# Linear attention and a local transformer: the last group's denominators by two transfers, and statistics moved to the projection's end

**Profiler page.** The page is one execution under the profiler, slowest core; times in us unless marked ns, Lnnn a source line. Parts: engine busy times, 40 slices in busy tenths (PEclk is TensorE's granted clock), DMA queues, the critical chain, the costliest instruction groups (busy, mean ns, idle before and its releaser), DMA issues.

```text
span 3473.6 us, 96643 instructions
## 1 busy us (share of the span) xinstructions
PE 3330.0 (96%) x36960; PEld 2498.5 (72%) x36960; DVE 2736.3 (79%) x8256; ACT 2518.9 (73%) x5629; POOL 1536.3 (44%) x1547
## 2 busy tenths in 40 slices
PE   7898889887799999999999999999999999999999
PEld 4555545554588787788788788888788888888887
DVE  4767777777688888888888888888888888888886
ACT  5667776666577777777777777777777777777775
POOL 4444444444444444444444444444444444444443
PEclk9999999999899999999999999999999999999999
DMA  6756676654422222222222222222222222222211
GB/s 159 174 128 139 126 154 144 141 100 87 134 63 62 73 66 62 73 67 62 73 66 62 73 67 62 73 66 62 73 68 62 72 67 62 72 69 62 71 45 43
DMA packets 289965, 293.94 MB, mean 85 GB/s; under 512 B 40960, under 2 KB 221536, under 8 KB 288992
## 3 DMA queue, kind: packets, MB, share of 16 engines
q1 hardware_dynamic: 289504, 287.74, 34.7%
HBM read 104.89 MB, written 58.73 MB: 47 GB/s over the span
## 4 chain that ended last, share of the span: by engine, by line
PE 73%; DVE 1%; POOL 0%; ACT 0%; issue 0%; DMA 0%; SPq 0%; DVEq 0%; POOLq 0%
PE f_ps L1575 19%; PE f_ps L1683 16%; PE f_ps L1695 10%; PE f_ps L1660 6%; PE f_ps L1639 4%; PE f_ps L1580 3%; PE f_ps L1602 3%; PE f_ps L1620 3%; PE f_ps L1649 2%; PE f_ps L1609 2%; PE f_ps L1688 2%; PE f_ps L1624 2%; PE f_ps L1667 1%; PE f_ps L1561 0%; ACT pr L1491 0%
## 5 line engine op out<-in xcount | busy, mean ns | idle before, releaser
L1246 POOL TENSOR_TENSOR turned<-qk,rot 128x256 f32<-128x256 f32 x512 | 405.4, 813 | 1250.5 <-ACT qk L1458 1235.4
L1575 PE MATMUL f_ps<-wqkv_s,hT 128*128 128x512 f32 x1536 | 707.2, 596 | 8.9 <-DMA hT<-xnT_dram 5.5
L1683 PEld LDWEIGHTS f_ps<-hnT,w_s 128*128 128x128 f32 x5120 | 591.7, 192 | 63.0 <-issue 59.8
L1326 DVE CUSTOM_DVE_ANT_0 pr<-f_ps,masks_s 128x192 f32<-128x192 f32 x1024 | 326.4, 355 | 360.7 <-PE f_ps L1609 358.7
L1683 PE MATMUL f_ps<-hnT,w_s 128*128 128x128 f32 x5120 | 592.5, 275 | 2.5 <-DVE hnT L1383 2.5
L1491 ACT ACTIVATE pr<-pr,nmax,rnorm 128x192 f32<-128x192 f32 x1024 | 545.0, 535 | 44.4 <-DVE nmax L1333 44.4
L1575 PEld LDWEIGHTS f_ps<-wqkv_s,hT 128*128 128x128 f32 x1536 | 276.9, 191 | 273.6 <-issue 186.7
L1343 DVE TENSOR_SCALAR pr<-pr,rsum 128x192 f32<-128x192 f32 x1024 | 445.4, 497 | 9.0
L1695 PE MATMUL f_ps<-w_s,act_u 128*128 128x256 f32 x1536 | 352.7, 379 | 0.0
L687 ACT ACTIVATE weights<-t_ps,four_s 128x1024 f32<-128x1024 f32 x320 | 326.4, 1132 | 26.1 <-PE t_ps L843 26.1
L1253 POOL TENSOR_TENSOR rnorm<-ssq,f_mhalf 128x8 f32<-128x8 f32 x128 | 255.7, 1998 | 163.9 <-DVE ssq L1303 163.9
(11 more groups left out here) (151 smaller groups left out, 6873.5 us busy)
## 6 DMA issues: line engine op xcount, KB each, us to landing
vw<-vw SPq DMA_DIRECT2D x628, 128.0 KB, 2.5
qkT<-parts_dram SPq DMA_DIRECT2D x384, 128.0 KB, 5.7
kT<-kT SPq DMA_DIRECT2D x124, 256.0 KB, 2.7
parts_dram<-shared SPq DMA_DIRECT2D x64, 384.0 KB, 3.1
xnT_dram<-xnT SPq DMA_DIRECT2D x8, 1025.0 KB, 5.4
xs<-x_dram SPq DMA_DIRECT2D x8, 1024.0 KB, 7.4
xn_dram<-xn SPq DMA_DIRECT2D x8, 1024.0 KB, 5.0
attn_dram<-ao SPq DMA_DIRECT2D x8, 1024.0 KB, 9.6
```

The lines of the kernel that those rows point to most:

```text
L1246: g.tensor_tensor(turned[:, heads, f], qk[:, heads, z], sines, ALU.mult).then_inc(done, 1)
L1326: last = v.tensor_tensor_reduce(out=chances(h), in0=ps[:, SCORES[p], k * 256:k * 256 + BAND], in1=mask_of(it)[:, HALF - k * HALF:HALF - k ...
L1575: last = mm(ps[:, b, :], rows, wqkv_s[:, l, c, i * INNER:(i + 1) * INNER], start=(c == 0), stop=(c == KC - 1))
L1683: last = mm(ps[:, UP[j // 2], o:o + P], w1_s[:, l, c, half * FULL + j * P:half * FULL + j * P + P], hnT[:, c, :], start=(c == 0), stop=(c ...
```

**Timings so far.**

| | before |
|---|---|
| median of three runs | 3471.38 us |
| profiled execution, its own time | 3475.38 us |
| its span | 3473.6 us |
| busy: TensorE, VectorE, ScalarE, GpSimd | 96%, 79%, 73%, 44% |

**Reference program.**

```python
xn = _layernorm(x, axis=-1)
# linear attention, 16 heads, feature map of degree two
q, k, v = (xn @ W.T split into heads for W in (Wq, Wk, Wv))
q, k = taylor_feature_map(q), taylor_feature_map(k)
kv = jnp.cumsum(k[..., None, :] * v[..., :, None], axis=2)
y = jnp.einsum('bhtD,bhtdD->bhtd', q, kv)
denom = jnp.sum(q * jnp.cumsum(k, axis=2), axis=-1, keepdims=True) + EPS
attn = (y / denom).transpose(0, 2, 1, 3).reshape(b, t, 256) @ Wo.T
x = x + attn + local_transformer(xn)      # two layers, the second part
```

**Patch.** Group 3 takes the way of the other groups up to the spread: its denominators are read into the flat tile, inverted, written back after the store of the next rows and the load of the rows after them have been issued, and spread once for 1024 columns; per tile a multiply and an add remain on VectorE. The statistics and variances of the next batch go to the end of the projection. Each of the four groups of the attention now normalises two of the next batch's rows, where groups 2 and 3 did two each and four followed the last group. GpSimd's root goes ahead of the first pair products. The stores of the normalised rows have a semaphore of their own. The index changes of the semaphores that follow from these are left out below.

```diff
@@ SyncE
-            def invert(b, g):
-                i, row = b * (GROUPS - 1) + g, ONE[g % 2]
+            def read_den(b, g):
                 sp.wait_ge(yT_ready, 2 * (b * GROUPS + g) + 2)
-                sp.dma_start(den_flat[:, :], yT[row:P:VP, g, :]).then_inc(den_in, 16)
-                sp.wait_ge(den_inverse, i + 1)
+                sp.dma_start(den_flat[:, :], yT[ONE[g % 2]:P:VP, g, :]).then_inc(den_in, 16)
+
+            def write_den(b, g):
+                sp.wait_ge(den_inverse, b * GROUPS + g + 1)
                 if g >= 1:
-                    sp.wait_ge(y_group, i)
-                sp.dma_start(den[row:P:VP, :], den_flat[:, :]).then_inc(den_out, 16)
+                    sp.wait_ge(y_group, b * (GROUPS - 1) + g)
+                elif b >= 1:
+                    sp.wait_ge(y_ready, b * TILES)
+                sp.dma_start(den[ONE[g % 2]:P:VP, :], den_flat[:, :]).then_inc(den_out, 16)
...
-                    invert(b, g)
+                    read_den(b, g)
+                    write_den(b, g)
+                read_den(b, GROUPS - 1)
                 if b + 1 < B:
                     store_xn(b + 1)
                 if b + 2 < B:
                     load(b + 2)
+                write_den(b, GROUPS - 1)
                 if b + 1 < B:
                     heads(b + 1)
@@ GpSimd
             def attention(b):
+                if b + 1 < B:
+                    root(b + 1)
                 pairs(b, 0)
                 pairs(b, 1)
-                if b + 1 < B:
-                    root(b + 1)
@@ VectorE
                 if t == 0:
-                    dve.wait_ge(yT_ready, 2 * (b * GROUPS + GROUPS))
                     dve.wait_ge(y_group, b * (GROUPS - 1) + g)
-                else:
-                    dve.wait_ge(y_tile, i)
-                v.stream_shuffle(den[:, cols], yT[:, g, cols], [ONE[odd]] * 32).then_inc(den_ready, 1)
-                dve.wait_ge(den_ready, i + 1)
-                v.reciprocal(den[:, cols], den[:, cols]).then_inc(rden_ready, 1)
-                dve.wait_ge(rden_ready, i + 1)
+                    dve.wait_ge(spread, SPREADS * (b + 1))
...
             def project(b, last=None):
                 if last is not None:
-                    for t in range(3):
-                        normalise(last, t)
-                for m in range(BLOCKS // 2):
+                    invert_den(last, GROUPS - 1)
+                for m in range(2):
+                    subtract_high(b, m)
+                if last is not None:
+                    spread_den(last, GROUPS - 1)
+                for m in range(2, BLOCKS // 2):
                     subtract_high(b, m)
                 dve.wait_ge(xnT_ready, b * TILES + TILES)
                 v.reduce_sum(xsum[:, :, :], xnT[:, :, 1:].rearrange("p c (t n) -> p c t n", n=P), AX).then_inc(xsum_ready, 1)
                 if last is not None:
-                    normalise(last, 3)
+                    for t in range(3):
+                        normalise(last, t)
                 for m in range(BLOCKS // 2, BLOCKS):
+                    subtract_high(b, m)
                     if last is not None:
-                        normalise(last, m)
-                    subtract_high(b, m)
+                        normalise(last, m - 1)
+                if last is not None:
+                    normalise(last, TILES - 1)
+                if b + 1 < B:
+                    for t in range(TILES):
+                        tile_stats(b + 1, t)
+                    variances(b + 1)
...
-                    if following is not None and g <= 1:
-                        for t in range(4 * g, 4 * g + 2):
-                            tile_stats(following, t)
-                    if following is not None and g >= 2:
-                        layer_norm(following, 2 * (g - 2))
-                        layer_norm(following, 2 * (g - 2) + 1)
+                    if following is not None:
+                        layer_norm(following, 2 * g)
+                        layer_norm(following, 2 * g + 1)
...
-                    if following is not None and g <= 1:
-                        for t in range(4 * g + 2, 4 * g + 4):
-                            tile_stats(following, t)
-                    if following is not None and g == 1:
-                        variances(following)
...
-                if following is not None:
-                    for t in range(TILES // 2, TILES):
-                        layer_norm(following, t)
...
             attention(B - 1, None)
+            invert_den(B - 1, GROUPS - 1)
+            spread_den(B - 1, GROUPS - 1)
             for t in range(TILES):
                 normalise(B - 1, t)
```

More of the change, by code:

```diff
@@ L124, in taylor_block @@
         stored = sem("stored")
+        xn_stored = sem("xn_stored")
         stats = sem("stats")
@@ L165, in taylor_block @@
         y_pair = sem("y_pair")
-        den_ready = sem("den_ready")
-        rden_ready = sem("rden_ready")
         y_tile = sem("y_tile")
@@ L181, in taylor_block @@
         PIECE = SEQ // 4
+        SPREADS = 2 * (GROUPS - 1) + 1
         UNITS = [(kind, i, pair) for kind, i, pair in
@@ L218, in load @@
                 sp.dma_start(xs[:, :, :], x[b].rearrange("(t p) d -> p t d", p=P)).then_inc(x_in, 16)
-            def invert(b, g):
-                i, row = b * (GROUPS - 1) + g, ONE[g % 2]
+            def read_den(b, g):
                 sp.wait_ge(yT_ready, 2 * (b * GROUPS + g) + 2)
-                sp.dma_start(den_flat[:, :], yT[row:P:VP, g, :]).then_inc(den_in, 16)
-                sp.wait_ge(den_inverse, i + 1)
+                sp.dma_start(den_flat[:, :], yT[ONE[g % 2]:P:VP, g, :]).then_inc(den_in, 16)
+            def write_den(b, g):
+                sp.wait_ge(den_inverse, b * GROUPS + g + 1)
                 if g >= 1:
-                    sp.wait_ge(y_group, i)
-                sp.dma_start(den[row:P:VP, :], den_flat[:, :]).then_inc(den_out, 16)
+                    sp.wait_ge(y_group, b * (GROUPS - 1) + g)
+                elif b >= 1:
+                    sp.wait_ge(y_ready, b * TILES)
+                sp.dma_start(den[ONE[g % 2]:P:VP, :], den_flat[:, :]).then_inc(den_out, 16)
             def store_xn(b):
                 sp.wait_ge(xn_ready, b * TILES + TILES)
-                sp.dma_start(xn_d[b].rearrange("(t p) d -> p t d", p=P), xn[:, :, :]).then_inc(stored, 16)
+                sp.dma_start(xn_d[b].rearrange("(t p) d -> p t d", p=P), xn[:, :, :]).then_inc(xn_stored, 16)
             def store_xnT(b):
@@ L291, in _ @@
                     sp.dma_start(*later[b]).then_inc(later_in, 16)
-            sp.wait_ge(stored, 16 * (2 * B - 1))
+            sp.wait_ge(xn_stored, 16 * B)
+            sp.wait_ge(stored, 16 * (B - 1))
             sp.wait_ge(xnT_stored, 16 * B)
@@ L321, in normalise @@
             def normalise(b, n):
-                pool.wait_ge(spread, 2 * (b * (GROUPS - 1) + n) + 2)
+                pool.wait_ge(spread, SPREADS * b + 2 * n + 2)
                 for c in range(0, SEQ, PIECE):
@@ L389, in layer_norm @@
                     if b >= 1:
-                        dve.wait_ge(stored, 16 * (2 * b - 1))
+                        dve.wait_ge(xn_stored, 16 * b)
                 v.scalar_tensor_tensor(xn[:, t, :], xs[:, t, :], mv[:, t, 0:1], rstd[:, t:t + 1].to_broadcast([P, DIM]),
@@ L394, in invert_den @@
             def invert_den(b, g):
-                dve.wait_ge(den_in, 16 * (b * (GROUPS - 1) + g + 1))
+                dve.wait_ge(den_in, 16 * (b * GROUPS + g + 1))
                 v.reciprocal(den_flat[:, :], den_flat[:, :]).then_inc(den_inverse, 1)
             def spread_den(b, g):
-                dve.wait_ge(den_out, 16 * (b * (GROUPS - 1) + g + 1))
+                dve.wait_ge(den_out, 16 * (b * GROUPS + g + 1))
                 v.stream_shuffle(den[:, :], den[:, :], [ONE[g % 2]] * 32).then_inc(spread, 1)
             def keep_den(b, g):
-                dve.wait_ge(spread, 2 * (b * (GROUPS - 1) + g) + 1)
+                dve.wait_ge(spread, SPREADS * b + 2 * g + 1)
                 v.tensor_scalar_mul(den[:, :], den[:, :], keep_s[:, g % 2:g % 2 + 1]).then_inc(spread, 1)
@@ L592, in copy_out @@
             def copy_out(b, t):
[L593 to L596, removed]
+                if t == 0 and b >= 1:
+                    act.wait_ge(stored, 16 * b)
                 act.wait_ge(ao_ps, b * TILES + t + 1)
```

**After the run.** About level: a run takes 0.22% less time than it did.

The changed kernel takes 3467.42 us (median of 20 runs, 3461.9 to 3477.0) against 3475.35 us of the kernel before (20 runs, 3468.41 to 3481.22). The ratio is 0.9978, interval [0.9972, 0.9984]: by the ratio 7.6 us faster, between 5.6 and 9.7. The forecast was 17 us faster, 3454 us within 3445 to 3464; the measured time lies above that range.

The account below looks back on a forecast made before the run. TensorE was taken to run almost without a gap between batches, VectorE alone to pace the tail. Seven boundaries at 1.8 us (12.6 us) plus 4.5 us in the tail gave 17 us: 3454 us, between 3445 and 3464.

Parts of the forecast that it names:

- the tail: Behind the last attention: VectorE alone sets the pace; after a later start eight tiles run at TensorE's pace, 4.5 us gained.
- the boundaries: Seven stretches between two batches, where TensorE works almost without a gap: 1.8 us gained at each, 12.6 us together.
- The projection: Between batches: removing eight per-tile reciprocals and shuffles, mostly off the path, shortens the 1.59 us wait; 1.2 us gained, seven times.
- The first group: First group of an attention: two normalised rows replace four statistics instructions, root may give some back; 0.6 us gained, seven times.
- The statistics in idle time: Moved statistics and variances, about 4.2 us, fit into VectorE's 6.66 us of idle time before the attention's first mask.
- The way to a slower kernel: At seven boundaries the denominators' write lands 4 us late, blocking VectorE: 28 us lost, 3482 us; chance of slower 0.06.

Follow-up runs that it names:

- all six kernels with either part of the change: The changed kernel and five experiments: all but the kernel before and the one with the new denominators in the tail alone; ratios 0.9967 to 0.9978.
- the eight kernels: The kernel before, the changed kernel and six experimental variants of these two; ratios to the kernel before from 0.9967 to 0.9989.
- the first four experiments: Kernel before with new denominators in tail alone, 0.9989; changed kernel with statistics, rows, root put back, 0.9978; with per-tile shuffle and reciprocal, 0.9978; with eight rows put back, 0.9975.

**Why the forecast of 17 us missed: the tail came, the boundaries did not.**

The forecast was a gain of 12.6 us at the seven boundaries between batches and 4.5 us in the tail behind the last attention; 7.6 us were measured. The main cause of the small result: of the stages that repeat, only the tail (31.39 to 26.89 us) brought time. At six of the seven boundaries, from the first transpose of a projection to the first state matmuls of the attention, the kernel became 0.35 us slower (49.26 to 49.61): it saved 0.7 us in the projection and gave back over 1.0, because two tiles of the output are normalised behind VectorE's last subtraction and the moved statistics come behind them. With these tiles put ahead of the subtractions and all else kept, the seven boundaries fell from 345.92 to 337.90 us, so that 7.5 of the 12.6 us forecast for them were there against the 345.43 of the kernel before. The time was then 0.9967 of the kernel before, with an interval of 0.9955 to 0.9979 that overlaps the changed kernel's, so it is the boundaries that show this, not the time.

The tail. I said that VectorE sets the pace, that the start would come later by a transfer and a spread, that TensorE would then set the pace, and that 4.5 us are gained. This part holds: the transfer's issue to the spread took 1.92 us (2.5 estimated), the spread 1.33, TensorE's eight tiles 8.78 us without a gap, the gain 4.50 us. The new way behind the last attention alone gave 3.8 us, ratio 0.9989.

The projection. I took 1.2 us for each of seven, since the removed reciprocals stand ahead of ScalarE's copy of the values. This is the first step that failed. The wait for that copy did shrink, but only from 1.59 to 0.88 us, and 0.88 us is what it is in all six kernels with either part of the change, and also in the first projection of the kernel before, which has no tiles to normalise; so 0.7 us was the most there was. Nor does it hang on the reciprocals: with shuffle and reciprocal kept for each tile, and only statistics, rows and root moved, the wait was 0.88 us as well, since the four normalised rows no longer stand ahead of VectorE's first tile. I also left out the other end: the changed order puts tiles 6 and 7 behind the last subtraction, and TensorE needs them for its last two output tiles. It waits there, and the sixteen matmuls of the last four tiles end 0.47 us later relative to their start (4.17 us instead of 3.70). The projection went from 38.65 to 38.43 us, 0.2 us for the 1.2 forecast. With one tile or none behind the subtraction it took 37.96.

The first group. I took 0.6 us of gain because two normalised rows are shorter than four statistics instructions, and said that the root might give some back. This is the second step that failed, and the one with the wrong sign: the state matmuls came 11.17 us behind the projection, where they had come 10.59. The rows are not shorter there. Two took 1.64 us beside GpSimd's pair products, where two undisturbed ones in the kernel before take 0.88; the four statistics took 2 x 0.74 us. With the rows put back the state matmuls came after 10.66 us. These are the timeline's rows of the kernel before for two undisturbed rows and for the statistics in the first group:

```profile
610.19 0.88 DVE L391 SCALAR_TENSOR_TENSOR xn<-xs,t_mv,t_rstd 128x256 f32<-128x256 f32 x2
...
683.65 0.74 DVE L376 BATCH_NORM_STATS2 t_st<-xs 128x6 f32<-128x256 f32 x2
...
685.98 0.74 DVE L376 BATCH_NORM_STATS2 t_st<-xs 128x6 f32<-128x256 f32 x2
```

The rest is the root's lateness: it waits for the variances, which stand behind two tiles and eight statistics, and the pair products stand behind the root. In the changed kernel the root ends 3.84 us after TensorE has started the scores, and VectorE's masks and rows run beside the late pair products. With no tile behind the last subtraction it ends 1.38 us after, and the state matmuls came after 10.0 to 10.7 us.

The statistics in idle time. I took about 4.2 us for them and said that they fit into 6.66 us of idle VectorE. They took 3.5 us (2.70, 0.64 and 0.17) and fit, and the argument was still wrong: VectorE had the time, but GpSimd behind it had not. An idle gap is free only if what waits for the work that is put there can wait too.

The way to a slower kernel that I named, a write of the denominators that lands late and blocks VectorE, did not happen. The spread at 760.29 us follows the second subtraction with no wait. This is VectorE's timeline of the changed kernel in that projection:

```profile
760.29 1.30 DVE L409 STREAM_SHUFFLE den<-den 128x1024 f32<-128x1024 f32 x1
```

The stages don't add up to the measured 7.6 us. In the two profiled executions the first part ends 4.84 us sooner (872.94 to 868.10 us): 4.50 in the tail and 0.87 ahead of the first batch's state matmuls, a stretch that takes 47.7 to 50.3 us in the eight kernels, less 0.49 at the boundaries. The later groups of an attention take 45.8 to 50.8 us in the kernel before, from one attention to the next, and their sum over eight batches is 385.5 us before and 385.4 after. What repeats is less, about 4.5 - 6 x 0.35 + 0.3 = 2.7 us. The changed kernel's profiled execution took 3470.47 us, 3 us above its median, that of the kernel before 3475.38, its median.

The granted clock of the executions points to where the rest lies. In the 35 executions of the kernel before that were measured beside the first four experiments its mean is 0.9916, in the 20 of the changed kernel 0.9936, and within one kernel the time falls with it: the changed kernel took 3477.0 us at 0.991 and 3464.6 at 0.995 (mean of four). At 0.993, the level that they share most often, the kernel before took 3471.0 us (mean of seven) and the changed kernel 3468.5 (mean of eight). That is 2.5 us, close to the 2.7 of the stages; the other 5 us or so come with the clock. Whether the change raised the clock, or the executions happened to have it, stays open: no run separates the two.

**What to carry to other kernels.**

When work is moved into an engine's idle gap, follow the chain behind it: the moved statistics were free for VectorE, but root and pair products on GpSimd hung on them, and two short tiles ahead of them turned a gain of over 1 us per boundary into a loss of 0.35. Look too at what runs beside the new place: a tile of 0.63 us took 2.4 us beside GpSimd's subtractions, and the statistics at the same place took no longer than elsewhere. Keep the last producer that another engine needs ahead of fillers, and put fillers behind it, not consumers of an earlier stage. Where one engine alone sets the pace, as in the tail, the sum of its rows is the forecast; where four interlock, look for the second wait that takes over when the first shrinks, here 0.7 us of gain and not 1.2. Two changes that shorten the same wait don't add up once either of them brings it to its floor.

**What the runs showed of the hardware.**

A VectorE instruction with two operands in SBUF stretches beside a two-input GpSimd instruction. The multiply of a tile takes 0.34 us at 676.73 and 1.26 us at 674.38, where GpSimd's subtraction starts 0.04 us earlier and two of them take 2.32; the add behind it takes 1.13 instead of 0.29 beside GpSimd's second one. So the mean of the multiply rose from 445 to 543 ns with the same shape. Statistics, which read one operand, don't stretch: eight take 2.70 us from 672.63, 0.04 us behind GpSimd's start, and 2.70 us from 677.31 with GpSimd idle. The Trainium skill, "SBUF — State Buffer", section "Who interferes with whom", says that a VectorE instruction with two SBUF inputs contends with a GpSimd instruction that reads SBUF, that the shared ports are an exclusive lock, and that the order of issue decides which of the two blocks. The trace agrees: GpSimd's subtraction started first, and with two of them in 2.32 us it ended near 675.50; the multiply ended at 675.64, and the add at 676.81, 0.15 us behind the second subtraction's end near 676.66.

TensorE at times stops for up to 3.4 us with nothing in the profile that releases it, and sometimes it then runs at a lower clock. Here is one in the kernel before: the timeline's row, and the windows of it with the busy time of each engine, the granted clock, the DMA share and GB/s.

```profile
184.83 0.42 PE L859 MATMUL t_ps<-weights,vals 128*32 128x256 f32 x3 [2.76 <-issue]
```

```profile
182.00:185.00 3.00, 0.24 (x6) 0.17 (x9) 0.26 (x1) 0.16 (x1) 3.00 (x3) 1.00 0.41 83
185.00:188.00 3.00, 2.92 (x42) 1.38 (x38) 1.98 (x7) 1.54 (x2) 1.62 (x6) 0.69 0.02 5
188.00:191.00 3.00, 2.64 (x40) 1.11 (x36) 0.86 (x4) 1.73 (x4) 0.00 (x0) 0.75 0.14 32
```

After 2.76 us without a matmul the granted clock is 0.69 and 0.75 for two windows, a mix of 2.4 and 1.2 GHz, and the group around it takes 19.47 us, where 15 to 16 are usual. Another stop, of 1.56 us at 708.76 us, left the clock at 1.00 in the nine us behind it. Stops of 0.2 to 3.4 us of this kind occur in all eight profiles, six to eleven in each, and not at random places: in all eight one comes ahead of the same matmul, the second of eight transposes of a state, and is over between 493.7 and 497.4 us, with a length of 0.84 to 2.58 us. This is its row in the kernel before; in the changed kernel it is 1.75 us:

```profile
497.39 0.31 PE L811 MATMUL t_ps<-id_s,shared 128*32 128x128 f32 x4 [1.10 <-issue]
```

Their lengths differ from one execution to the next, so single executions can be compared only in stages without such a stop, where the rows repeat: the boundaries of the changed kernel do so to 0.01 us. What causes the stops, no run here tells.
